# Three more embedding tables by one-hot products, pair matmuls of two samples, and the first dense layer moved behind the next tile's pairs

**Profile.** How to read it: one execution, slowest core, us unless ns; L and a number is a source line. 1 busy time by engine, 2 the same in 40 slices (tenths; PEclk the granted TensorE clock), 3 DMA queues, 4 the chain that set the end, 5 groups by cost and what they waited for, 6 DMA issues and landing times.

```text
span 127.1 us, 3559 instructions
## 1 busy us (share of the span) xinstructions
PE 104.5 (82%) x1444; PEld 86.7 (68%) x1444; DVE 65.1 (51%) x148; ACT 75.5 (59%) x156; POOL 79.8 (63%) x72
## 2 busy tenths in 40 slices
PE   0004999999999998992599999998999894999992
PEld 0003776646556885471589999997999773998890
DVE  4106797596698592929403698920246320066211
ACT  4036697596698999929046666287167736355111
POOL 1878888888888888888777887878787720000000
PEclk9999999999999999999559999999999999599999
DMA  2996478576486999742121202112121210000000
GB/s 54 244 237 180 150 218 234 156 209 231 136 231 206 260 246 229 249 133 92 41 67 44 67 26 67 41 41 67 41 67 46 62 41 0 5 5 5 0 0 1
DMA packets 6218, 14.08 MB, mean 111 GB/s; under 512 B 1963, under 2 KB 2387, under 8 KB 6056
## 3 DMA queue, kind: packets, MB, share of 16 engines
q1 hardware_dynamic: 4028, 9.41, 26.5%
q0 software_dynamic: 2176, 4.46, 12.7%
HBM read 13.87 MB, written 0.00 MB: 109 GB/s over the span
## 4 chain that ended last, share of the span: by engine, by line
PE 43%; DMA 31%; DVE 10%; SPq 6%; issue 5%; ACT 4%; DVEq 0%; ACTq 0%
PE gram L335 23%; DMA ids_bc<-ids_onehot_dram 19%; PE gram L348 12%; DMA rows<-w_second_dram 11%; PE layer L361 4%; DVE onehot L537 3%; PE turned L316 3%; DVE z L555 2%; DVE table_lo L540 2%; ACT z L461 2%; SPq L239 2%; SPq L240 2%; PE layer L370 1%; ACT feats_b L454 1%; DVE feats_a L546 1%
## 5 line engine op out<-in xcount | busy, mean ns | idle before, releaser
L278 POOL DMA_INDIRECT rows<-tbl_dram,ids_sb x68 | 79.6, 1171 | 22.8 <-issue 20.4
L301 PE MATMUL gram<-onehot,table_hi 125*128 125x512 f32 x72 | 24.2, 461 | 12.2 <-DVE onehot L537 11.3
L537 DVE TENSOR_SCALAR onehot<-ids_bc,const_sb 125x512 fp32r<-125x512 int32 x54 | 23.0, 493 | 17.5 <-DMA ids_bc<-ids_onehot_dram 17.5
L555 DVE COPY_PREDICATED z<-mask_sb,gram 27x128 f32<-27x128 int32 (+1 forms) x64 | 17.8, 278 | 21.2 <-ACT z L461 19.9
L301 PEld LDWEIGHTS gram<-onehot,table_hi 125*128 125x128 f32 x72 | 13.8, 200 | 20.2 <-DVE onehot L537 17.1
L461 ACT ACTIVATE z<-gram 27x128 f32<-27x128 f32 (+1 forms) x64 | 16.3, 255 | 18.3 <-PE gram L335 17.7
L305 PE MATMUL gram<-onehot,table_lo 125*128 125x512 f32 x72 | 19.0, 407 | 0.8 <-DVE table_lo L540 0.8
L435 ACT ACTIVATE distance<-ids_bc,const_sb 125x512 f32<-125x512 int32 x18 | 12.1, 722 | 9.4 <-DMA ids_bc<-ids_onehot_dram 7.4
L305 PEld LDWEIGHTS gram<-onehot,table_lo 125*128 125x128 f32 x72 | 13.3, 192 | 6.4 <-DVE table_lo L540 3.7
L335 PE MATMUL gram<-feats_a 128*27 128x27 f32 x512 | 14.1, 193 | 3.1 <-DVE feats_b L546 3.1
L335 PEld LDWEIGHTS gram<-feats_a 128*27 128x27 f32 x512 | 13.7, 110 | 3.9 <-DVE feats_b L546 3.3
(11 more groups left out here) (21 smaller groups left out, 53.1 us busy)
## 6 DMA issues: line engine op xcount, KB each, us to landing
table_raw<-small_tables_dram SPq DMA_DIRECT2D x9, 448.0 KB
ids_bc<-ids_onehot_dram SPq DMA_DIRECT2D x9, 250.0 KB
rows<-tbl_dram,ids_sb POOLq DMA_INDIRECT x68, 5.1
w<-w_first_dram SPq DMA_DIRECT2D x1, 1024.0 KB
w_sb<-w_dram SPq DMA_DIRECT2D x1, 512.0 KB, 13.1
table_raw<-small_tables_dram SPq DMA_DIRECT2D x9, 52.0 KB
fixed_t<-dense_t_dram SPq DMA_DIRECT2D x1, 256.0 KB, 14.5
rows<-w_second_dram SPq DMA_DIRECT2D x1, 128.0 KB
```

The costliest lines, as they stand in the source:

```text
L278: pool.indirect_dma_start(rows[:, t, n, :], None, tables[f], bass.IndirectOffsetOnAxis(ap=ids_sb[:, t, n:n + 1], axis=0),).then_inc(rows_l ...
L301: pe.matmul(gram[:, b, :], table_hi[:, b, c, :], onehot[:, b, c, :], start=(c == 0), stop=False)
L537: dve.tensor_scalar(onehot[:, b, c, :], ids_bc[:, b, :], row_id[:, c:c + 1], None, ALU.is_equal).then_inc(dve_onehot[b], 1)
L555: last = dve.copy_predicated(z_view(t, q, j), mask, column_view(t, q, j, 0))
```

**Timings so far.**

| | before |
|---|---|
| time, median of 3 runs | 130.96 us (129.99 to 131.86) |
| span of the profiled execution | 127.1 us |
| TensorE matmuls busy | 104.5 us (82%) |
| VectorE, ScalarE, GpSimd busy | 65.1, 75.5, 79.8 us |
| first matmul starts | 11.30 us |
| last one-hot product ends | 56.4 us |
| `pairs` of tile 0 start, of tile 3 start | 61.96 us, 107.06 us |
| last gather is issued | 101.94 us |
| DMA moved | 14.08 MB, mean 111 GB/s |

**Task.**

```python
e = jnp.stack([tbl_0[ids[:, 0]], ..., tbl_25[ids[:, 25]]], axis=1)
combined = jnp.concatenate([dense[:, None, :], e], axis=1)      # 512 x 27 x 128
interactions = jnp.einsum('bfd,bgd->bfg', combined, combined)
z = jnp.concatenate([dense, interactions[:, iu, ju]], axis=1)   # upper triangle, 351
h = jnp.concatenate([z, dense], axis=1)                         # 512 x 607
h = jnp.maximum(h @ W_top1 + b_top1, 0.0)                       # 607 -> 512
h = jnp.maximum(h @ W_top2 + b_top2, 0.0)                       # 512 -> 256
y = h @ W_top3                                                  # 256 -> 1
```

**Change tried.** Twelve tables go by one-hot products: the nine of 1000 rows and three of 1250 rows (10 chunks each, three on ScalarE), with tables padded to 128 partitions and ids as 16-bit integers. 56 gathers are left of 68. The one-hot chunks lie in a ring of 16, high and low matmuls alternate chunk by chunk, the low part is made in pieces of two chunks, and four banks of `gram` take the products. The first table comes in two halves, and its ids and the constants are loaded from ScalarE's queue. A pair matmul takes two samples (64 weight columns, 54 moving columns), the two strips of 64 partitions in alternation, so 64 matmuls per tile. A tile's pairs fill all four banks of `gram`, so `pairs(t)` waits until tile t-1 is merged. The first layer has two banks of its own, and `turned` is left with one bank where it had two. The first half of the gathered copies moves from ScalarE to VectorE. The order on TensorE, ScalarE and VectorE changes as shown.

```diff
-ONEHOT_ROWS = 1000
-CHUNK_ROWS = 125
-CHUNKS = ONEHOT_ROWS // CHUNK_ROWS
-ONEHOT = [f for f in range(TABLES) if ROWS[f] == ONEHOT_ROWS]
+SMALL = [f for f in range(TABLES) if ROWS[f] == 1000]
+MEDIUM = [f for f in range(TABLES) if ROWS[f] == 1250]
+ONEHOT = SMALL + MEDIUM[:3]
 GATHERED = [f for f in range(TABLES) if f not in ONEHOT]
+K = len(ONEHOT)
+CHUNKS = [8 if f in SMALL else 10 for f in ONEHOT]
+ACT_CHUNKS = [2 if f in SMALL else 3 for f in ONEHOT]
...
+FIRST_ACT = [sum(ACT_CHUNKS[:i]) for i in range(K + 1)]
+LO_CHUNKS = 2
+FIRST_LO = [c // LO_CHUNKS for c in FIRST_CHUNK]
 BUFFERS = 3
-ROUNDS = len(ONEHOT) // BUFFERS
...
-ACT_CHUNKS = CHUNKS - DVE_CHUNKS
...
+IDS_GROUPS = [(0, 1), (1, 4), (4, 8), (8, 12)]
+GROUP_OF = {first: g for g, (first, _) in enumerate(IDS_GROUPS)}
...
...
+TWO = 2 * SLOTS
+PER_BANK = 8
...
-            "p (k n) -> p k n", k=KTILES)
-        ids_bc = sb("ids_bc", [CHUNK_ROWS, BUFFERS, BATCH], I32)
-        distance = sb("distance", [CHUNK_ROWS, ACT_CHUNKS, BATCH])
-        onehot = sb("onehot", [CHUNK_ROWS, BUFFERS, CHUNKS, BATCH], F32R)
+        table_raw = sb("table_raw", [P, BUFFERS, MOST, D])
+        table_hi = sb("table_hi", [P, BUFFERS, MOST, D], F32R)
+        table_lo = sb("table_lo", [P, BUFFERS, MOST, D], F32R)
+        ids_bc = sb("ids_bc", [P, K, BATCH], I16)
+        distance = sb("distance", [P, max(ACT_CHUNKS), BATCH])
+        onehot = sb("onehot", [P, RING, BATCH], F32R)
...
-        feats = [sb(f"feats_{b}", [P, P * SLOTS]) for b in "ab"]
...
+        w1_more = z[:, :, :, :].rearrange("p t k s -> p (t k s)").rearrange("p (k n) -> p k n", k=KTILES)
...
-            last = first_col + q + 4 * (BLOCKS_OF_STRIP[q] - 1)
-            return cols.rearrange("p k (s c) -> p c k s", c=SLOTS)[:, first_col + q:last + 1:4]
+            return feats[t % 2][:, :].rearrange("p (s f) -> p f s", f=STRIP)[:, first:first + count, :]
+        def two_samples(t, strip, i):
+            first = (2 * UNIT_SAMPLES * strip + 2 * i) * STRIP
+            return feats[t % 2][:, first:first + 2 * STRIP]
+        def column_view(q, j, first_col):
+            first = SLOTS * (j % 2) + first_col + q
+            cols = gram[STRIP * j:STRIP * j + SLOTS, 0:BANKS, 0:PER_BANK * TWO]
+            return cols.rearrange("p k (s c) -> p c k s", c=TWO)[:, first:first + 4 * (BLOCKS_OF_STRIP[q] - 1) + 1:4]
...
+            def load_table(i):
+                if i >= BUFFERS:
+                    sp.wait_ge(lo_done, FIRST_LO[i - BUFFERS + 1])
+                sp.dma_start(table_raw[:, i % BUFFERS, 0:CHUNKS[i], :], small_tables[i]
+                             ).then_inc(table_loaded[i % BUFFERS], 16)
+            def load_ids(g):
+                first, end = IDS_GROUPS[g]
+                ids = ids_onehot[first:end, :].unsqueeze(0).to_broadcast([P, end - first, BATCH])
+                sp.dma_start(ids_bc[:, first:end, :], ids).then_inc(ids_bc_loaded[g], 16)
...
             for t in range(TILES):
-                if t == TILES - 1:
-                    pool.wait_ge(w1_summed, 1)
...
-            def product(v, b):
-                pe.wait_ge(product_copied[b], v + 1)
-                pe.wait_ge(hi_done[b], v + 1)
-                for c in range(CHUNKS):
-                    if c < DVE_CHUNKS:
-                        pe.wait_ge(dve_onehot[b], v * DVE_CHUNKS + DVE_CHUNKS + c + 1)
+            def product(i):
+                b, bank = i % BUFFERS, i % PRODUCT_BANKS
+                if i >= PRODUCT_BANKS:
+                    pe.wait_ge(product_copied, i - PRODUCT_BANKS + 1)
+                if i:
+                    pe.wait_ge(hi_done, i + 2)
+                for c in range(CHUNKS[i]):
+                    if not i and c % (CHUNKS[0] // 2) == 0:
+                        pe.wait_ge(hi_done, c // (CHUNKS[0] // 2) + 1)
+                    place = (FIRST_CHUNK[i] + c) % RING
+                    if c < DVE_CHUNKS[i]:
+                        pe.wait_ge(dve_onehot, FIRST_DVE[i] + c + 1)
                     else:
-                        pe.wait_ge(act_onehot[b], v * ACT_CHUNKS + ACT_CHUNKS + c - DVE_CHUNKS + 1)
-                    pe.matmul(gram[:, b, :], table_hi[:, b, c, :], onehot[:, b, c, :],
+                        pe.wait_ge(act_onehot, FIRST_ACT[i] + c - DVE_CHUNKS[i] + 1)
+                    pe.matmul(gram[:, bank, :], table_hi[:, b, c, :], onehot[:, place, :],
                               start=(c == 0), stop=False)
-                pe.wait_ge(lo_done[b], v + 2)
-                for c in range(CHUNKS):
-                    last = pe.matmul(gram[:, b, :], table_lo[:, b, c, :], onehot[:, b, c, :],
-                                     start=False, stop=(c == CHUNKS - 1))
-                last.then_inc(product_done[b], 1)
+                    if c % LO_CHUNKS == 0:
+                        pe.wait_ge(lo_done, FIRST_LO[i] + c // LO_CHUNKS + 1)
+                    pe.matmul(gram[:, bank, :], table_lo[:, b, c, :], onehot[:, place, :],
+                              start=False, stop=(c == CHUNKS[i] - 1)).then_inc(chunk_used, 1)
...
-                    if n >= 2:
-                        pe.wait_ge(turned_read, n - 1)
+                    if n:
+                        pe.wait_ge(turned_read, n)
                     for k, f in enumerate(GROUPS[g]):
-                        last = pe.transpose(turned[n % 2][:, k, :], rows[:, t, GATHERED.index(f), :], identity)
+                        last = pe.transpose(turned[:, k, :], rows[:, t, GATHERED.index(f), :], identity)
...
-            def pairs(t, units=range(UNITS), interleaved=False):
-                pe.wait_ge(feats_fixed, (4 if t < 2 else t + 3))
+            def pairs(t):
+                pe.wait_ge(feats_fixed, (t + 1) * len(FIXED_PIECES))
+                pe.wait_ge(feats_gaps, 2)
                 pe.wait_ge(turned_read, (t + 1) * len(GROUPS))
-                if t < 2:
-                    for b in range(BUFFERS):
-                        pe.wait_ge(product_copied[b], ROUNDS + 1)
+                if t == 0:
+                    pe.wait_ge(product_copied, K)
                 else:
-                    pe.wait_ge(h1_act, (t - 1) * NT_1 // 2)
-                    pe.wait_ge(h1_dve, (t - 1) * NT_1 // 2)
-                for group in ([units] if interleaved else [[j] for j in units]):
-                    for i in range(UNIT_SAMPLES):
-                        k, column = divmod(i, PER_BANK)
-                        for j in group:
-                            sample = UNIT_SAMPLES * j + i
-                            vectors = feats[t % 2][:, sample * SLOTS:(sample + 1) * SLOTS]
-                            last = pe.matmul(
-                                gram[STRIP * j:STRIP * j + SLOTS, 2 * (t % 2) + k,
-                                     column * SLOTS:(column + 1) * SLOTS],
-                                vectors, vectors, start=True, stop=True)
-                            if i == UNIT_SAMPLES - 1:
-                                last.then_inc(gram_unit, 1)
-            def first_layer(t, ns=range(NT_1)):
+                    pe.wait_ge(z_merged, t * UNITS)
+                for i in range(UNIT_SAMPLES):
+                    k, column = divmod(i, PER_BANK)
+                    for strip in range(STRIPS):
+                        last = pe.matmul(
+                            gram[2 * STRIP * strip:2 * STRIP * (strip + 1), k, column * TWO:(column + 1) * TWO],
+                            two_samples(t, strip, i),
+                            two_samples(t, strip, i).rearrange("p (b f) -> p b f", b=2)[:, :, 0:SLOTS],
+                            start=True, stop=True)
+                        if i == UNIT_SAMPLES - 1:
+                            last.then_inc(gram_strip, 1)
+            def first_layer(t):
                 pe.wait_ge(z_merged, (t + 1) * UNITS)
                 if t == 0:
-                    pe.wait_ge(w1_summed, 1)
-                for n in ns:
+                    pe.wait_ge(z_dense, 16 * len(DENSE_STRIPS))
+                    pe.wait_ge(w1_summed, W1_PIECES)
+                else:
+                    pe.wait_ge(h1_act, t * NT_1 // 2)
+                    pe.wait_ge(h1_dve, t * NT_1 // 2)
+                for n in range(NT_1):
                     for kt in range(KTILES):
-                        last = pe.matmul(layer1_out(t, n), w1[:, kt, n * P:(n + 1) * P], z[:, t, kt, :],
+                        last = pe.matmul(layer1_out(n), w1[:, kt, n * P:(n + 1) * P], z[:, t, kt, :],
                                          start=(kt == 0), stop=(kt == KTILES - 1))
...
-            with pe.Fori(0, ROUNDS - 1) as v:
-                for b in range(BUFFERS):
-                    product(v, b)
             pe.wait_ge(consts_loaded, 16)
+            for i in range(0, 5):
+                product(i)
             transposes(0, [0, 1])
-            product(ROUNDS - 1, 0)
+            product(5)
             transposes(0, [2, 3])
-            product(ROUNDS - 1, 1)
-            transposes(0, [4])
-            product(ROUNDS - 1, 2)
```

(239 more changed lines are left out.)

178 lines of the change are left out of this document (58 added, 120 removed).

**Estimate beforehand.** The prediction took TensorE to bound the kernel before. It summed 65.5 us up to `pairs(0)`, 67.5 from there and 2 for the clock to a span of 135, plus 3.9 to 139 us device time, range 129 to 146.

**Effect.** Slower: a run takes 19.7% more time than it did.

The changed kernel took 156.60 us (median of 4 runs, 155.77 to 157.49), the kernel before 131.41 us on the same chip: 1.197 times as long, 95% interval 1.188 to 1.207. The forecast was 139 us with a range of 129 to 146.

The account below looks back on a forecast made before the run.

Parts of the forecast that it names:

- the 2 us for the clock: TensorE's gaps should cost some 2 us of halved clock, as after the gap near 60 us in the kernel before.
- the fold: Sixteen copies and merges behind a tile's pairs, 5.2 us, hidden before; `pairs(1)` about 11.5 us after the start of `pairs(0)`.
- the end: From the start of `pairs(3)` to the kernel's end: 19 us.
- The direction: The changed kernel was predicted slower with chance 0.70, within 2% 0.15, faster 0.15.
- The front: Up to `pairs(0)`: first matmul near 7 us, products end near 64, `pairs(0)` starts near 65.5 instead of 62.
- about 5 us for transposes: Seven groups of transposes among the one-hot products, with one bank of `turned`, cost about 5 us.
- The pairs themselves: Two-sample pair matmuls, alternating strips: about 3.7 us a tile, some 13 us less in all.
- The two stretches between pairs: From the end of one tile's pairs to the start of the next: 17 and 16 us.
- The sum: Span 65.5 + 67.5 + 2 = 135 us, with 67.5 from `pairs(0)` to the end; device time 139 us.
- 3.9 us above the profiled span: The device time was taken as 3.9 us above the span of 135 us, giving 139 us.

**Why the prediction was wrong.**

The main cause of the loss: in the new order TensorE stands still while ScalarE and VectorE fold a whole tile's pair products into `z`, twice on the path (9.0 and 6.3 us), and its clock falls. With three quarters of the fold left out (most of `z` is then not computed) and the waits on it cut down to match, the kernel took 138.9 us instead of 156.6: 17.7 of the 25.2 us by which the changed kernel is slower than the one before. The step of the prediction that failed is the size of its terms: most of all the 2 us for the clock, where 9.7 were measured, then the fold and the end, and a sum that came out below its terms.

- **The direction and its reason were right.** The prediction said slower, because a tile's strips end together, its fold is no longer hidden, and the next pairs wait for it. The chance given to slower was 0.70. The size was far off, 139 us against 156.6, and outside the range of 129 to 146.
- **The front, up to the first tile's pairs, was sized nearly right.** The prediction let the first tile's pairs start at 65.5 us; they started at 67.7. It put TensorE's first matmul near 7 us, it came at 8.4; it allowed about 5 us for transposes, and TensorE stalled 2.4 and 1.8 us before them for VectorE's copies out of the one bank.
- **That the front's growth would be paid in full was not so.** With the twelve tables alone, on the old tail, the kernel took 129.3 us, a ratio of 0.9975 to the kernel before (0.994 to 1.001). The pairs started 4.6 us later there, and the tail took 60.4 us instead of 65.1, at full clock throughout. So what three more tables add in front explains almost none of the 25 us.
- **The pairs themselves were sized right.** Predicted 3.7 us for a tile, measured 3.94 at full clock. Two of the four tiles took 6.3 and 5.8 us, because they ran partly at 1.2 GHz (granted clock 0.58 and 0.64 over them), and again 3.94 each with the gaps filled.
- **The fold was undersized.** The prediction took a merge for as long as before and let `pairs(1)` start 11.5 us after `pairs(0)`; it was 13.3. A merge, VectorE's masked copy of products into `z`, took 401 ns instead of 278, since the new layout writes every second sample. With the same reads and contiguous writes the merges took 278 ns again, `pairs(1)` started 11.2 us after `pairs(0)`, and the kernel took 146.8 us, a part of that gain by way of the clock. I had looked at the reads and the count of merges, not at the stride of what they write.
- **The clock was the largest miss.** The prediction had 2 us for it, by one gap of the kernel before. The changed kernel had a mean clock of 0.80 behind the start of the first pairs. With the waits filled by matmuls of no use, which bring no operand sooner, it took 146.9 us at 0.98: the clock cost 9.7. The term has to grow with the waits that a new order brings; the forecast named several of them and then took the price of one. The Trainium skill has this in "TensorE: Matmul & The Clock Gate", section "Loop structure matters more than you think": a loop with a long wait for DMA ahead of each matmul leaves TensorE idle, and the matmul behind it runs cold. The trace agrees, with a wait for VectorE in the place of one for DMA: behind 9.0 us of it the pairs took 6.3 us, and 3.94 once the wait was filled.
- **The end was too short.** From the last tile's pairs to the end the forecast had 19 us; it was 25.0. The third layer of tile 2 stands ahead of the first layer of tile 3 on TensorE, and it waits for a relu that VectorE does behind all merges of tile 3: 6.3 us idle, and then 6.18 us for a first layer that takes 3.84. With the gaps filled the end took 22.3 us, so 3.3 of the 6.0 us were waits that the forecast had too short, and the rest was clock. The two stretches between pairs were right at full clock: forecast 17 and 16 us, measured 17.3 and 16.6 with the gaps filled, 18.7 and 17.8 without.
- **The sum did not hold what the terms said.** By the terms as written, start to start of the first two tiles, pairs, stretch, pairs, stretch and end, 11.5 + 3.7 + 17 + 3.7 + 16 + 19 = 70.9, the tail is 3.4 us longer than the 67.5 that went into the sum. Against that, the forecast put the device time 3.9 us above the profiled span, from a median and the span of another execution; within one execution it was 2.1 (156.74 and 154.6). Summed rightly, its own terms give about 140.5 us, still inside its range and 16 below what was measured.

With merges contiguous and gaps filled in one kernel, 140.6 us remained, 1.084 times the kernel before. What remains is waits at full clock. The kernel with contiguous merges and unfilled gaps shows them in its tail: 6.9 and 4.3 us for the fold, 5.8 for relus, 4.5 for the copies of transposes out of one bank, where the kernel before waited 0.8, 0.5 and 2.4 us. What each is worth in time was not tried, and `turned` with two banks beside the new pairs was not run. Nor does any run tell whether the two-sample pairs could pay with two banks for a half tile each.

**What to carry to other kernels.**

A cheaper matmul that fills twice the PSUM can cost more than it saves when it takes away the second buffer: the next tile then waits for the consumer's whole time. Strips that end together do the same at the last tile, since nothing of it can be folded early; there a second buffer does not help (with two halves of `gram` and one-sample pairs 4.3 us of waiting stayed). Price every new wait of TensorE twice, once for its length and once for the slow matmuls behind it. When a layout changes, look up the write stride of each small copy that follows, and not only what it reads.

**What the runs showed of the hardware.**

- VectorE's predicated copy of 27 x 128 fp32 from PSUM took 278 ns with contiguous writes and 401 ns with writes to every second element; ScalarE's copies of the same shape and stride took 254 and 264. The Trainium skill, "SBUF — State Buffer", section "Door 1: The DMA port swizzle", says that SBUF has 16-byte lines and that accesses can stride by up to four fp32 for free. For ScalarE that nearly holds here, for the predicated copy it does not; the measurement decides.
- Pair matmuls of 27 columns alternating over two strips ran 64 in 1.95 us in the kernel before. Alternating over four strips, 128 in a row, TensorE stopped up to 1.9 us at a time with no cause in the profile, and a tile took 4.5 to 6.6 us. What stops it was not found.
- The clock fell after far shorter waits than 9 us: in the kernel with a quarter of the fold, `pairs(1)` came behind 3.9 us of idle time and took 5.49 us at a granted clock of 0.69, where it takes 3.94 at full clock.
